# Squares of h, B and C moved to ScalarE, the sum of h moved ahead of the gate products, and GpSimd's norm scales shortened, in a macaron block

## The edit

- The mean square of h: VectorE's `bn_stats` and `bn_aggr` and two small operations go. ScalarE squares `hb` in four operations that accumulate a sum per token into `hsq`, in a new step `h_squares` before the third gate activation; GpSimd scales it and adds epsilon in `tail`.
- VectorE's step `mixed`, the sum of h, stands ahead of the first two gate products instead of behind them.
- B and C: VectorE's copy out of PSUM and its squaring go; ScalarE does both in a new step `bc_take`, between the second z activation and the second `tm_copy`. VectorE's addition of epsilon goes to GpSimd.
- GpSimd's `norms`: ten operations become five, with one power of twice the width.
- VectorE's copies `ctot` and `turns[:, 0]` go, read in place by what follows; the addition that made `phase_c` goes, since the phase now starts from its offset.

```diff
             def norms(b, q):
-                step(pool.tensor_scalar(asmall[:, 0, :], var, LN_EPS, None, ALU.add))
-                step(pool.tensor_tensor(arstd[:, m, :], asmall[:, 0, :], minus_half[:, 0, :], ALU.pow))
-                step(pool.tensor_tensor(asmall[:, 1, :], arstd[:, m, :], arstd[:, m, :], ALU.mult))
-                step(pool.tensor_tensor(asmall[:, 2, :], asmall[:, 1, :], var, ALU.mult))
-                step(pool.tensor_scalar(asmall[:, 3, :], asmall[:, 2, :], RMS_EPS, None, ALU.add))
-                step(pool.tensor_tensor(asmall[:, 0, :], asmall[:, 3, :], minus_half[:, 0, :], ALU.pow))
-                step(pool.tensor_tensor(azr[:, m, :], arstd[:, m, :], asmall[:, 0, :], ALU.mult))
-                step(pool.tensor_scalar(asmall[:, 1, :], amv[:, m, :, 0], -1.0, None, ALU.mult))
-                pool.tensor_tensor(offset[:, m, 0, :], asmall[:, 1, :], azr[:, m, :], ALU.mult)
-                pool.tensor_tensor(offset[:, m, 1, :], asmall[:, 1, :], arstd[:, m, :], ALU.mult).then_inc(arstd_ready, 1)
+                after(pool, arstd_ready, n)
+                pool.tensor_scalar(asmall[:, 0, :], var, 1.0 + RMS_EPS, LN_EPS * RMS_EPS, ALU.mult, ALU.add)
+                pool.tensor_scalar(asmall[:, 1, :], var, LN_EPS, None, ALU.add)
+                step(pool.tensor_scalar(asmall[:, 2, :], amv[:, m, :, 0], -1.0, None, ALU.mult))
+                step(pool.tensor_tensor(ascale[:, m, :, :], asmall[:, 0:2, :], minus_half[:, 0:2, :], ALU.pow))
+                pool.tensor_tensor(offset[:, m, :, :], asmall[:, 2:3, :].broadcast_to([P, 2, TT]), ascale[:, m, :, :],
+                                   ALU.mult).then_inc(arstd_ready, 1)
...
             def bc_norms(b, q):
-                pool.tensor_tensor(bc_n[:, 1, :], bc_n[:, 0, :], half8[:, :], ALU.pow).then_inc(bc_norm_ready, 1)
+                step(pool.tensor_tensor(bc_n[:, 1, :], bc_n[:, 0, :], half8[:, :], ALU.pow))
+                pool.tensor_scalar(bc_n[:, 2, :], bc_n[:, 1, :], RMS_EPS, None, ALU.add).then_inc(bc_norm_ready, 1)
...
             def tail(b, q):
-                pool.wait_ge(hmv_ready, SQ * b + q + 1)
-                pool.tensor_tensor(hsm[:, 2, :], hsm[:, 1, :], minus_half[:, 0, :], ALU.pow).then_inc(hr_ready, 1)
+                pool.wait_ge(hsq_ready, SQ * b + q + 1)
+                step(pool.tensor_scalar(hsm[:, 0, :], hsq[:, :], 1.0 / P, RMS_EPS, ALU.mult, ALU.add))
+                pool.tensor_tensor(hsm[:, 1, :], hsm[:, 0, :], minus_half[:, 0, :], ALU.pow).then_inc(hr_ready, 1)
...
+            def bc_take(b, q):
+                n = SQ * b + q
+                act.wait_ge(bct_ps_ready, n + 1)
+                after(act, bcn_ready, n)
+                tokens = pb["bct"][:, 0:2 * TT * DS].rearrange("p (g n) -> p g n", n=DS)
+                act.activation(bc_tm[:, :, :], tokens, ACT.Copy)
+                act.activation(bc_sq[:, :, :], tokens, ACT.Square).then_inc(bc_sq_ready, 1)
...
+            def h_squares(b, q):
+                n = SQ * b + q
+                act.wait_ge(mix_read, n + 1)
+                after(act, hnt_ps_ready, n)
+                after(act, hr_ready, n)
+                for t in range(TT):
+                    r = act.activation(hn[:, t, :], hb[:, t, :], ACT.Square, accum_out=hsq[:, t:t + 1])
+                r.then_inc(hsq_ready, 1)
...
                 do(silu_gate, at(-8), 1)
                 do(c_places, at(-6))
+                do(h_squares, at(-7))
                 do(silu_gate, at(-8), 2)
...
                 do(silu_z, at(-5), 1)
+                do(bc_take, at(-5))
                 do(tm_copy, at(-6), 1)
...
             def bc_squares(b, q):
-                dve.wait_ge(bct_ps_ready, n + 1)
-                step(dve.tensor_copy(bc_tm[:, :, :], pb["bct"][:, 0:2 * TT * DS].rearrange("p (g n) -> p g n", n=DS)))
-                step(dve.tensor_tensor(bc_sq[:, :, :], bc_tm[:, :, :], bc_tm[:, :, :], ALU.mult))
+                dve.wait_ge(bc_sq_ready, n + 1)
                 dve.reduce_sum(bc_n[:, 0, :], bc_sq[:, :, :], axis=mybir.AxisListType.X).then_inc(bc_n2_ready, 1)
             def bc_normed(b, q):
-                step(dve.tensor_scalar(bc_n[:, 2, :], bc_n[:, 1, :], RMS_EPS, None, ALU.add))
                 step(dve.reciprocal(bc_n[:, 0, :], bc_n[:, 2, :]))
...
             def mixed(b, q):
                 dve.tensor_tensor(hb, hb, pb["mix"].rearrange("p (t d) -> p t d", t=TT), ALU.add).then_inc(mix_read, 1)
-                dve.wait_ge(mix_read, n + 1)
-                for t in range(TT):
-                    r = dve.bn_stats(hstats[:, t, :], hb[:, t, :])
-                step(r)
-                after(dve, hr_ready, n)
-                for t in range(TT):
-                    r = dve.bn_aggr(hmv[:, t, :], hstats[:, t, :])
-                step(r)
-                step(dve.tensor_tensor(hsm[:, 0, :], hmv[:, :, 0], hmv[:, :, 0], ALU.mult))
-                dve.scalar_tensor_tensor(hsm[:, 1, :], hsm[:, 0, :], RMS_EPS, hmv[:, :, 1], ALU.add, ALU.add).then_inc(hmv_ready, 1)
...
                 do(route_stats, at(-7))
+                do(mixed, at(-5))
                 do(ffn_hidden, at(-6), 0)
                 do(ffn_hidden, at(-6), 1)
-                do(mixed, at(-5))
                 do(ffn_hidden, at(-6), 2)
```

More of the change, by code:

```diff
@@ L54 @@
 LARGEST = 5e34
-C_NORM1, C_NORM2, C_CONVB, C_CONVBC, C_ALOG, C_DTB, C_D, C_OFFC, C_OFFB, C_TAPBC = 0, 1, 2, 4, 5, 6, 7, 9, 10, 11
+C_NORM1, C_NORM2, C_CONVB, C_CONVBC, C_ALOG, C_DTB, C_D, C_OFFC, C_TAPBC = 0, 1, 2, 4, 5, 6, 7, 9, 11
 NCOL = 15
@@ L243, in macaron @@
         amv = sb("amv", [P, 4, TT, 2])
-        arstd = sb("arstd", [P, 4, TT])
+        ascale = sb("ascale", [P, 4, 2, TT])
         phase = sb("phase", [P, 2, CB + 1])
@@ L253, in macaron @@
         astats = sb("astats", [P, TT, 6])
-        azr = sb("azr", [P, 4, TT])
         offset = sb("offset", [P, 4, 2, TT])
-        asmall = sb("asmall", [P, 4, TT])
+        asmall = sb("asmall", [P, 3, TT])
         half8 = sb("half8", [P, 2 * TT])
@@ L261, in macaron @@
         bc_n = sb("bc_n", [P, 3, 2 * TT])
-        ctot = sb("ctot", [P, TT, CT])
         cmid = sb("cmid", [P, TT, CT])
@@ L265, in macaron @@
         refs = sb("refs", [P, TT, CT])
-        turns = sb("turns", [P, 3, CB])
-        phase_c = sb("phase_c", [P, CB])
+        turns = sb("turns", [P, 2, CB])
         phase_b = sb("phase_b", [P, CB])
@@ L276, in macaron @@
         hf = part(1, [P, FC, BT])
-        hmv = sb("hmv", [P, TT, 2])
-        hstats = sb("hstats", [P, TT, 6])
-        hsm = sb("hsm", [P, 3, TT])
+        hsq = sb("hsq", [P, TT])
+        hsm = sb("hsm", [P, 2, TT])
         banks = [pair[:, k, :] for pair in (ps_a, ps_b, ps_go, ps_tr) for k in range(2)]
@@ L365, in macaron @@
          sine_c_done, sine_b_done, cf_ready, cfs_ready, bf_ready, cfx_ready, tm_ps_ready, tm_ready, gram_ps_ready,
-         gram_ready, ds_ps_ready, state_ready, o_ps_ready, y_ready, mix_ps_ready, hmv_ready, hr_ready, hn_ready,
+         gram_ready, ds_ps_ready, state_ready, o_ps_ready, y_ready, mix_ps_ready, hsq_ready, hr_ready, hn_ready,
          hnt_ps_ready, hnt_ready, gate_ps_ready, up_ps_ready, silu_g_done, hf_ready, ffn_ps_ready, mixer_done,
@@ L372, in macaron @@
             "phase_b", "sine_c", "sine_b", "cf", "cfs", "bf", "cfx", "tm_ps", "tm", "gram_ps", "gram", "ds_ps",
-            "state", "o_ps", "y", "mix_ps", "hmv", "hr", "hn", "hnt_ps", "hnt", "gate_ps", "up_ps", "silu_g", "hf",
+            "state", "o_ps", "y", "mix_ps", "hsq", "hr", "hn", "hnt_ps", "hnt", "gate_ps", "up_ps", "silu_g", "hf",
             "ffn_ps", "mixer_done", "dt_read", "oy", "chunk_logs", "hb", "state_clear", "own_act", "own_dve_front",
@@ L377, in macaron @@
         u_ps_ready, z_ps_ready, silu_u_done, silu_z_done = ([sem(f"m_{n}{k}") for k in range(2)] for n in ("u_ps", "z_ps", "silu_u", "silu_z"))
-        (bc_raw_ready, bc_conv_ready, bc_rep_ready, logs_ready, h_added, rep_c_read, rep_b_read, mix_read) = (
-            sem("m_" + n) for n in ("bc_raw", "bc_conv", "bc_rep", "logs", "h_added", "rep_c_read", "rep_b_read", "mix_read"))
+        (bc_raw_ready, bc_conv_ready, bc_sq_ready, bc_rep_ready, logs_ready, h_added, rep_c_read, rep_b_read, mix_read) = (
+            sem("m_" + n) for n in ("bc_raw", "bc_conv", "bc_sq", "bc_rep", "logs", "h_added", "rep_c_read", "rep_b_read", "mix_read"))
         def xt_slot(turn):
@@ L490, in pool_mixer_const @@
             pool.memset(half8[:, :], 0.5).then_inc(m, 1)
-            pool.memset(phase[:, 0, 0:1], 0.0).then_inc(m, 1)
+            pool.wait_ge(col_in, 16)
+            pool.tensor_scalar(phase[:, 0, 0:1], col[:, C_OFFC:C_OFFC + 1], 0.0, None, ALU.add).then_inc(m, 1)
             pool.memset(pow_in[:, 0:1], float(np.e)).then_inc(m, 1)
@@ L578, in log_refs @@
                 after(pool, bf_ready, n - 1)
-                refs_own.step(pool.tensor_tensor(refs[:, :, :], cinc[:, :, :], ctot[:, :, :], ALU.subtract))
-                refs_own.settle()
```

(27 more changed lines are left out.)

## The program it belongs to

```python
x = x + 0.5 * _L0_ffn_ref(_layernorm(x), ...)      # shared expert + top-2 of 8 experts
x = x + _L0_attn_ref(_layernorm(x), ...)           # the mixer
x = x + 0.5 * _L0_ffn_ref(_layernorm(x), ...)      # the same experts again

# _L0_attn_ref
h = x + _mixer(_rmsnorm(x, norm1_w), ...)
hn = _rmsnorm(h, norm2_w)                          # v = mean(x * x); x * rsqrt(v + EPS) * w
return h + silu(hn @ gate_w.T) * (hn @ up_w.T) @ down_w.T

# _mixer: projections, a causal convolution of 4 taps, then per step
Bm = Bm / (norm(Bm) + EPS);  Cm = Cm / (norm(Cm) + EPS)      # 16 values each
dt = softplus(dt_raw + dt_bias);  A = exp(A_log)
S = 1 / (1 + dt**2 * A)
w = S * (w - dt * A * ys + dt * B * u);  ys = ys + dt * w;  o = ys @ C
out = (o + D * u) * silu(z) @ out_proj_w.T
```

## Where the time went without the edit

| what | value |
|---|---|
| median of 3 runs | 762.79 us (762.25 to 763.61) |
| the profiled execution | 760.17 us, span 758.4 us |
| TensorE (PE) busy over the span | 633.6 us, 84% |
| VectorE (DVE) busy | 554.9 us, 73% |
| GpSimd (POOL) busy | 519.1 us, 68% |
| ScalarE (ACT) busy | 373.3 us, 49% |
| 260 to 307 us: PE, DVE, ACT, POOL busy | 36.50, 41.30, 38.54, 36.20 us, granted clock 0.78 |
| 343.5 to 380 us: the same | 34.91, 30.76, 26.42, 27.89 us, granted clock 1.00 |
| 489 to 525 us: the same | 32.74, 34.79, 18.01, 26.03 us, granted clock 1.00 |

### Its profile

The page is one execution under the profiler, slowest core; times in us unless marked ns, Lnnn a source line. Parts: engine busy times, 40 slices in busy tenths (PEclk is TensorE's granted clock), DMA queues, the critical chain, the costliest instruction groups (busy, mean ns, idle before and its releaser), DMA issues.

```text
span 758.4 us, 13660 instructions
## 1 busy us (share of the span) xinstructions
PE 633.6 (84%) x3768; PEld 468.9 (62%) x3768; DVE 554.9 (73%) x1706; ACT 373.3 (49%) x705; POOL 519.1 (68%) x656
## 2 busy tenths in 40 slices
PE   3378969999943578989999999898988889999991
PEld 2245548888841245656666667565765658888960
DVE  4666666656529988897989899999875556566638
ACT  1122215455413889686867766564213225454535
POOL 3787784666654886896979768876785745666650
PEclk9999989999985778999999999999999999999996
DMA  9511222333215000000000000000000133333228
GB/s 262 176 45 54 79 70 75 93 86 93 73 48 200 0 1 1 0 2 1 1 1 1 2 8 9 18 12 22 23 29 30 54 101 84 84 90 91 73 67 286
DMA packets 49368, 46.34 MB, mean 61 GB/s; under 512 B 8456, under 2 KB 42861, under 8 KB 49296
## 3 DMA queue, kind: packets, MB, share of 16 engines
q1 hardware_dynamic: 40592, 28.54, 13.6%
q0 software_dynamic: 8704, 16.93, 6.8%
HBM read 25.30 MB, written 21.19 MB: 61 GB/s over the span
## 4 chain that ended last, share of the span: by engine, by line
PE 38%; POOL 22%; DVE 16%; issue 14%; ACT 5%; DMA 3%; SPq 1%; POOLq 1%; DVEq 0%; ACTq 0%
POOL ys L733 11%; POOL xs L717 8%; PE ps_tr L1709 4%; PE ps_go L1709 3%; PE ps_tr L1944 2%; PE ps_tr L2111 2%; PE ps_go L1880 2%; PE ps_go L1884 2%; PE ps_go L2098 2%; PE ps_go L2059 1%; PE ps_tr L1897 1%; DMA arena<-ys 1%; PE ps_go L1930 1%; PE ps_b L1931 1%; PE ps_a L2049 1%
## 5 line engine op out<-in xcount | busy, mean ns | idle before, releaser
L733 POOL DMA_INDIRECT ys<-arena,dest x144 | 140.8, 978 | 87.0 <-issue 64.7
L717 POOL DMA_INDIRECT xs<-rows,pos x128 | 126.6, 989 | 51.2 <-issue 35.9
L2111 PE MATMUL ps_tr<-w_down_e,arena 128*128 x384 | 50.7, 275 | 0.0
L1556 DVE TENSOR_TENSOR hid<-silu_a,ps_a 128x512 f32<-128x512 f32 x36 | 24.8, 688 | 34.0 <-ACT silu_a L1048 34.0
L1556 DVE TENSOR_TENSOR hid<-silu_a,ps_b 128x512 f32<-128x512 f32 x36 | 24.7, 687 | 33.2 <-ACT silu_a L1048 33.2
L2111 PEld LDWEIGHTS ps_tr<-w_down_e,arena 128*128 128x128 f32 x384 | 46.7, 192 | 0.0
L1028 ACT ACTIVATE silu_a<-ps_a 128x512 f32<-128x512 f32 x32 | 19.1, 597 | 54.4 <-PE ps_a L2049 53.3
L1057 ACT ACTIVATE arena<-ps_go 128x512 f32<-128x512 f32 x72 | 42.6, 592 | 2.0 <-PE ps_go L2098 2.0
L2098 PE MATMUL ps_go<-ident,hid 128*128 128x128 f32 x288 | 43.2, 273 | 0.2
L1523 DVE TENSOR_TENSOR hid<-silu_a,ps_b 128x512 f32<-128x512 f32 x32 | 21.9, 687 | 28.4 <-PE ps_b L2051 26.5
L2098 PEld LDWEIGHTS ps_go<-ident,hid 128*128 128x128 f32 x288 | 35.4, 140 | 10.2 <-DVE hid L1556 1.0
(11 more groups left out here) (362 smaller groups left out, 1975.9 us busy)
## 6 DMA issues: line engine op xcount, KB each, us to landing
arena<-xs SPq DMA_DIRECT2D x144, 65.0 KB, 1.9
rows<-ys SPq DMA_DIRECT2D x8, 512.0 KB, 3.7
arena<-ys SPq DMA_DIRECT2D x8, 512.0 KB, 7.0
ys<-arena,dest POOLq DMA_INDIRECT x144
x<-in_L_attn_x SPq DMA_DIRECT2D x8, 256.0 KB, 4.9
arena<-in_L_ffn_ew SPq DMA_DIRECT2D x4, 512.0 KB, 6.9
xs<-rows,pos POOLq DMA_INDIRECT x128, 2.4
out<-x SPq DMA_DIRECT2D x8, 256.0 KB, 2.9
```

Source lines behind the costliest of these rows:

```text
L717: pool.indirect_dma_start(xs, bass.IndirectOffsetOnAxis(pos[:, n, i:i + 1], 0), rows[:, n * TT + i % TT, :], None).then_inc(scattered, 16)
L733: pool.indirect_dma_start(ys, bass.IndirectOffsetOnAxis(dest[:, i:i + 1], 0), y_out[:, p % YRING, j, :], None, bounds_check=2 * TOK - 1, o ...
L1556: dve.tensor_tensor(hid[:, p % 2, 0, :].rearrange("p (j h) -> p j h", j=2), silu_a[:, p % 2, :].rearrange("p (j h) -> p j h", j=2), ps_pai ...
L2111: r = pe.matmul(ps_answers(p)[:, j * P:(j + 1) * P], hid_t[:, p % 2, at:at + P], w_down_e[:, bass.ds(which[2 * p + j], 1), k, :].rearrange ...
```

## Forecast, written ahead of the run

TensorE was taken to bound the mixer's middle, VectorE its routing blocks. Middle +2.4 us, routing -4 and first blocks about -3 made net about -4.5 us, so 758.3 us, range 751 to 765.

## Timing with the edit

The edit cost 0.76% of the run time.

| | before | after |
|---|---|---|
| median | 762.93 us (11 runs: ten at 760.66 to 764.07, one at 1630.69, left out of the ratio) | 768.38 us (11 runs, 764.01 to 773.72) |
| ratio after / before | | 1.0076, 95% interval 1.0047 to 1.0105 |
| the profiled execution | 760.17 us, span 758.4 us | 771.75 us, span 770.0 us |
| VectorE busy over the span | 554.9 us | 532.8 us |
| ScalarE busy | 373.3 us | 385.9 us |

The kernel is slower by 0.8%, about 5.5 us, although VectorE has 22 us less to do. The times after also lie further apart, and they go with the clock: the run of 764.01 us had a mean granted clock of 0.951, those of 771.75 and 773.72 us had 0.931. The profiled execution lies above the median, so its trace shows more lost time than the 5.5 us: its span is 11.6 us longer than that of the trace before.

What follows compares the result with a forecast made beforehand.

Steps and rivals of the forecast that it cites:

- The middle is set by TensorE: Mixer's middle blocks: TensorE busy 35.04 of 36.20 us; B and C on ScalarE add 0.6 us a block, +2.4 in sum.
- The squares of h are free: Mixer: four ScalarE squarings, about 2 us, fit its 3.6 us wait for the third gate product if VectorE's sum is timely.
- The strongest way to slower: Third gate product: ScalarE waits for VectorE's sum of h, 1 us in eight blocks; 771 us worst; chance of slower 0.22.
- VectorE loses about 4 us of busy time a block: Each mixer block: statistics, aggregations, an addition, B and C's copy and squaring, and small operations leave VectorE, about 4 us.
- Blocks with routing win 4 us, the first blocks 3 us: Mixer: two routing blocks fall from 36.5 towards 34.3 us, counted 2 us each; the first blocks give about 3 us.
- Moving the sum ahead costs nothing: Mixer: VectorE's sum of h ahead of the first two gate products costs VectorE nothing.
- GpSimd's shorter scales give nothing: Mixer: GpSimd's shorter norm scales have slack, so they give nothing.

## Review

### Why the prediction was wrong

It forecast 758.3 us, a gain of 4.5 us; measured were 768.38 us, a loss of 5.5 us, above the range's end of 765 us. The main cause of the outcome is that both moves put ScalarE work in front of operations that TensorE waits for: the squares of h in front of the third gate activation at the end of the mixer (4.7 us: with them behind it in the last two blocks alone, and B and C on VectorE, the kernel fell from 763.69 to 758.98 us; the traces place 2.2 us of it at that spot), and the copy and square of B and C in front of the copy of the normed features (3.3 to 5.7 us). VectorE's relief brought only about 2 us.

- *The middle is set by TensorE, which waits for ScalarE's copy of the normed features, and B and C lengthen that wait.* Right in mechanism, too small in size. The forecast was 0.6 us a block in four blocks, 2.4 us. The wait itself grew by only 0.34 us in a block (1.59 to 1.93 us, 1.16 to 1.50 us). The cost was more: 3.3 us with all else undone (764.36 against 761.07 us), and 5.7 us when two such operations were only added to the old kernel (767.44 against 761.79 us). The sum had no term for the clock. In the traced executions with 1.93 or 1.99 us at the wait near 360 us, a stretch at 1.2 GHz followed within 2 us, of 10.2 us in three of four and 3.4 us in one; in the four with 1.59 us none did. That the longer wait brings the fall is what these eight traces suggest; no run changed the wait alone.
- *The squares of h are free, in ScalarE's gap ahead of the third gate product.* This is the step that failed. The gap, ScalarE's wait for the gate product, was read from 307 to 489 us, where it is 3.6 us and where the squares did fit. At the end of the mixer TensorE has no projections left, gets to the gate sooner, and at once needs its bank again; the gap is 0.17 us there. TensorE's wait for the gate activation went from none to 2.8 us, and to 4.0 us with the sum behind the gate products.
- *The strongest way to slower: ScalarE waits for VectorE's sum ahead of the gate activation, 1 us in each of eight blocks, 771 us at worst.* The mechanism came true, but not in every block: TensorE waited for that activation once, at the end, and undoing this in the last two blocks was worth 4.7 us. The forecast gave slower a chance of 0.22. Its sum for this case does not fit its words: eight times 1 us is 8 us, and 762.8 + 8 x 0.6 + 8 is 775.6, not 771.
- *VectorE loses about 4 us of busy time a block.* Oversized. It lost 22.1 us in all, 2.8 a block. The addition to the norms of B and C, counted at 0.64 us, took 0.16 to 0.20 us in five of eight blocks; 0.64 was a mean with three long ones, and the delay of those passed to the product behind it.
- *Blocks with routing win 4 us, the first blocks 3 us, as VectorE sets the pace there.* The part on routing held where nothing covered it, the part on the first blocks did not. From the start of VectorE's final addition to x in the second block to that in the fifth, with the clock at 1.00, the traces with the squares on ScalarE and B and C on VectorE took 113.2 and 114.3 us, those of the old kernel and of the one with the squares undone 116.4 and 116.1 us: 2 to 3 us over three blocks, with TensorE busy 109 us in each. In the changed kernel it was 118.0 us, with a stretch of 6.8 us at half speed in it. In the first blocks next to nothing came: the first block's sum of h began at 309.22 us against 309.96 us. Over the whole kernel, with B and C on VectorE and the late squares behind the gate, having the squares on ScalarE and the sum ahead won 2.1 us (758.98 against 761.07 us).
- *Moving the sum ahead costs nothing.* Right, and more: with the squares on ScalarE it is worth 0.6%. With the order alone put back the kernel took 771.96 us.
- *GpSimd's shorter scales give nothing.* Right. With both moves and the order undone the rest of the change measured 0.9995 of the time before (0.9980 to 1.0011). GpSimd's own saving is small: the one power of 128x8 took 1.91 us, the two of 128x4 before it 1.04 and 1.17 us.

How the 4.7 us split is not fully settled. In the two traces 2.2 us are the mixer's end itself (43.8 against 41.6 us), with 2.8 us of waiting at the gate in the one and none in the other. Another 2.6 us lie in the last expert stage, whose code no kernel changed: 187.4 against 184.8 us, with two falls of the clock of 3.4 us each in its first 55 us in the one and none in the other. That stage was slow in five of the eight traces, in the changed kernel too, and no run shows what decides it. So some 3 us between single executions come from there, and the medians of five to eleven runs hold an unknown share of it.

### What to carry to other kernels

A gap on the receiving engine is a place for moved work only where it exists: look at it in every phase of the schedule, above all the last turns, where the engine that fed the gap has run out of other work and its semaphore waits become the path. An operation put on an in-order engine delays everything behind it, so ask first who waits for the next three operations, not how busy the engine is. And where TensorE sets the pace, price a longer wait with the clock as well: a third of a microsecond more in a wait of 1.6 us was followed by a half-speed stretch that cost about 5 us in three of four traces and 1.8 us in the fourth. A mean over eight instructions can also hide two kinds: look at single durations before counting one as saved.

### What the runs showed of the hardware

- The clock stayed at 1.2 GHz for 10.2 us, which began within 2 us of the end of a wait of 1.93 us, while TensorE was busy without a gap (5.00 of 5.00 us in two stretches running). The Trainium skill, "TensorE: Matmul & The Clock Gate", Part 1, says that the gate knows two levels and that recent activity sets it; this trace agrees on the levels (0.50 and 1.00), and its slow recovery under full load is what had not been expected.
- One program's times go with its mean clock: in four runs of one kernel 760.3 to 762.2 us at 0.944 to 0.947, in four 766.5 to 769.6 us at 0.932 to 0.935. The last expert stage, the same code in all kernels, took 187.2 to 187.4 us in the five traces with two falls of the clock in its first 55 us and 184.0 to 184.8 us in the three without. A difference of 0.5% between single executions here can be one in how often the clock falls.
- Three of eight products of 128x128 on VectorE took 1.13 to 1.65 us instead of 0.29 us. Each ran beside a 128x512 addition on GpSimd and ended with it to within 0.2 us.
- A ScalarE square with a per-row sum is two instructions: 298 ns for 128x128 and 187 ns to read the accumulator. Four of them took from 537.80 to 538.99 us, since each read overlaps the next square.
